# Two attentions and two expert layers on one core: where ScalarE empties the output bank of the second attention

**Trace summary.** How to read it: one execution, slowest core, us unless ns; L and a number is a source line. 1 busy time by engine, 2 the same in 40 slices (tenths; PEclk the granted TensorE clock), 3 DMA queues, 4 the chain that set the end, 5 groups by cost and what they waited for, 6 DMA issues and landing times. The chain is left out here.

```text
span 4849.3 us, 86388 instructions
## 1 busy us (share of the span) xinstructions
PE 4284.8 (88%) x30186; PEld 2269.7 (47%) x30186; DVE 3417.9 (70%) x7327; ACT 2918.7 (60%) x5516; POOL 1412.3 (29%) x1694
## 2 busy tenths in 40 slices
PE   7679999999999999968797859999999999965991
PEld 4345555555555555537464533333333333345661
DVE  5477777777777777737123869999999999935223
ACT  2247777777777777746111216888888888844110
POOL 3334444444444444416101851000000000016005
PEclk9769999999999999988898978999999999987996
DMA  6678888888888888836453762222222222233654
GB/s 207 213 234 261 263 269 253 263 261 267 264 260 263 271 252 260 260 104 206 148 178 117 275 197 53 69 63 65 69 67 67 63 65 69 51 116 105 182 177 153
DMA packets 589469, 846.55 MB, mean 175 GB/s; under 512 B 67896, under 2 KB 467248, under 8 KB 589081
## 3 DMA queue, kind: packets, MB, share of 16 engines
q1 hardware_dynamic: 576792, 808.74, 54.9%
q0 software_dynamic: 12288, 32.80, 2.2%
HBM read 466.57 MB, written 375.41 MB: 174 GB/s over the span
## 5 line engine op out<-in xcount | busy, mean ns | idle before, releaser
L893 ACT ACTIVATE Aa_probs<-Aa_pE 128x512 f32<-128x512 f32 x2048 | 1120.8, 605 | 446.3 <-PE Aa_pE L714 400.8
L818 DVE TENSOR_REDUCE Ba_nm<-Ba_pM 128x1 f32<-128x1024 f32 x1024 | 1236.1, 1221 | 88.9 <-PE Ba_pM L737 80.7
L893 ACT ACTIVATE Ba_probs<-Ba_pE 128x512 f32<-128x512 f32 x2048 | 1119.7, 595 | 195.2 <-PE Ba_pE L691 67.1
L821 DVE TENSOR_REDUCE Aa_mpart<-Aa_pM 128x1 f32<-128x512 f32 x1024 | 704.0, 688 | 384.1 <-PE Aa_pM L749 372.4
L749 PE MATMUL Aa_pM<-Aa_ks,Aa_qs 62*128 62x512 f32 (+3 forms) x2688 | 839.9, 397 | 5.6 <-DVE Aa_mpart L828 2.2
L737 PE MATMUL Ba_pM<-Ba_ks,Ba_qs 62*128 62x512 f32 x2048 | 757.9, 451 | 47.7 <-DMA Ba_ks<-kb_parts 44.0
L691 PE MATMUL Ba_pE<-Ba_qs,Ba_ks 64*128 64x512 f32 x2048 | 747.4, 444 | 0.0
L777 PE MATMUL Ba_pO<-Ba_probs,Ba_vals 128*32 128x256 f32 x8192 | 655.0, 391 | 60.2 <-ACT Ba_osb L914 59.8
L699 PE MATMUL Aa_pE<-Aa_qs,Aa_ks 64*128 64x512 f32 (+3 forms) x2048 | 648.2, 376 | 4.5 <-DMA Aa_qs<-maxima 2.8
L699 PEld LDWEIGHTS Aa_pE<-Aa_qs,Aa_ks 64*128 64x128 f32 x2048 | 336.2, 184 | 509.3 <-ACT Aa_probs L893 493.5
L777 PE MATMUL Aa_pO<-Aa_probs,Aa_vals 128*32 128x512 f32 x4096 | 545.8, 605 | 9.6 <-ACT Aa_probs L893 6.9
(11 more groups left out here) (247 smaller groups left out, 5032.0 us busy)
## 6 DMA issues: line engine op xcount, KB each, us to landing
Aa_bias<-relative_rows SPq DMA_DIRECT2D x512, 384.0 KB, 5.7
relative_rows<-Aa_relsb SPq DMA_DIRECT2D x512, 382.0 KB, 5.4
Aa_qs<-q_parts SPq DMA_DIRECT2D x384, 64.0 KB, 3.6
Aa_ks<-ka_parts SPq DMA_DIRECT2D x192, 128.0 KB, 5.9
Ba_qs<-q_parts SPq DMA_DIRECT2D x384, 64.0 KB, 2.3
Ba_ks<-kb_parts SPq DMA_DIRECT2D x192, 128.0 KB, 4.4
q_parts<-Ap_parts SPq DMA_DIRECT2D x32, 512.0 KB, 2.8
attended<-Aa_osb SPq DMA_DIRECT2D x64, 256.0 KB, 6.5
```

What stands on the lines that cost most here:

```text
L818: nc.vector.reduce_max(nm[:, u % 2, at:at + 1], both, AX.X, negate=True).then_inc(s["max_free"], 1)
L821: nc.vector.reduce_max(mpart[:, u % 2, at, 0:1], first, AX.X).then_inc(s["max_free"], 1)
L893: nc.scalar.activation(probs[:, g % 2, HEADS[n], :], pE[:, at_ring["s", g, n] % RING, :], ACT.Exp).then_inc(s["pe_free"], 1)
```

**Timings so far.**

| | before |
|---|---|
| median of 3 runs | 4859.62 us (4859.52 to 4865.02) |
| profiled execution | 4851.05 us, span 4849.3 us |
| PE busy in the span | 4284.8 us (88%) |
| VectorE busy | 3417.9 us (70%) |
| ScalarE busy | 2918.7 us (60%) |
| copies of `Ba_pO` | 64, median 580 ns, from 2959.0 to 4274.3 us |

**Reference program.**

```python
# x: (8, 1024, 256), f32; 16 heads of width 16
x = x + attn_a(layernorm(x))      # 4 key/value groups, bias by clipped distance
x = x + moe(layernorm(x))         # 32 experts, top 1, capacity 320
x = x + attn_b(layernorm(x))      # the second attention
x = x + moe(layernorm(x))
# attn_b, per batch entry:
q, k, v = proj(wq, bq), proj(wk, bk), proj(wv, bv)      # (16 heads, 1024, 16)
scores = einsum('bhqd,bhkd->bhqk', q, k) * scale
attn = softmax(scores, axis=-1)
out = einsum('bhqk,bhkd->bhqd', attn, v)
return out.reshape(B, L, D) @ wo.T + bo
```

**Change tried.** In the second attention the copy leaves its place behind the first exp of a unit's second step and goes to the first step, between the third and the fourth exp. In the loop that orders ScalarE's work that is three exps earlier. What the copy waits for, what it copies and what waits for it stay the same, and the first attention (`A`) keeps its order.

```diff
                 windows(([(LEAD_REL, 1, copy_relative)] if A else [])
-                        + [(0, 1, exp(0))] + ([] if A else [(-WIN - 1, WIN, copy_out)]) + [(0, 1, exp(1))]
-                        + ([(-WIN, WIN, copy_out)] if A else [])
-                        + [(0, 1, exp(2)), (0, 1, exp(3)), (LEAD_TURN, WIN, copy_max)])
+                        + [(0, 1, exp(0)), (0, 1, exp(1))]
+                        + ([(-WIN, WIN, copy_out), (0, 1, exp(2))] if A else [(0, 1, exp(2)), (-WIN, WIN, copy_out)])
+                        + [(0, 1, exp(3)), (LEAD_TURN, WIN, copy_max)])
```

**Forecast.** The prediction took TensorE to set the pace, with a hole at each unit boundary where it waits for the copy. Closing 0.43 us at each of 63 boundaries saves 27 us, from 4859.6 to about 4833 us, range 4812 to 4850.

**After the run.** The edit hardly moved the run time (-0.48%).

The median of five runs is 4833.36 us (4829.26 to 4848.33) against 4859.62 us before: ratio 0.9952, 95% interval 0.993 to 0.9975, so 12 to 34 us less.

What follows compares the result with a forecast made beforehand.

Steps and rivals of the forecast that it cites:

- TensorE's wait at the boundary sets the pace: At 63 unit boundaries TensorE waits about 0.95 us each, 59.8 us in all; neither ScalarE nor VectorE hides a shorter hole.
- the copy waits for the unit's last half-product: On ScalarE the moved copy waits for that product's end at 3522.64 and starts near 3522.68 instead of 3523.59.
- the fourth exp, now behind the copy, is what the half-product waits for: At the boundary the exp ends near 3523.74 and the half-product starts at 3523.84, leaving 0.5 to 0.6 us of hole.
- The sum: Over 63 unit boundaries, the half-product starts 0.43 us earlier at each: 27 us saved, 4859.6 to about 4833 us.
- the copy's start: On ScalarE, the copy starts 0.68 us after the unit's last half-product begins, near 3522.68.
- the exp behind it: On ScalarE, the fourth exp starts 0.46 us after the copy starts, near 3523.14.
- from the exp's start to the half-product: At the boundary, 0.70 us: the fourth exp takes 0.6 us and the half-product follows its end by 0.10.
- The way to a slower kernel: Last half-product's end reaches ScalarE over 0.5 us late; 0.15 us lost per boundary, about 4869 us; chance of slower 0.07.
- all 60 us could go: At the unit boundaries, the whole hole could close if the delayed fourth exp costs nothing; no separate chance given.

**Why the time fell, and how far the prediction held.**

The main cause: at each of 63 unit boundaries the first half-product with the values, on TensorE, waited 0.95 us for the copy of the output bank (59.8 us in all), since that copy stood on ScalarE behind an exp of the second step. With the copy two exps earlier (it now stands ahead of the fourth exp of the first step and the first exp of the second; the section on the change counts three) the same half-product waits 0.63 us for the fourth exp (40.4 us in all). The distance from copy to copy fell from 20.88 to 20.58 us, 63 x 0.30 = 19 us, and the timed median from 4859.6 to 4833.4 us (12 to 34 us less by the interval). TensorE's clock has no part in it: the granted clock was 1.00 from 3000 to 4200 us before and after. That it is the order on ScalarE is shown by moving the copy alone: behind the second exp 4882.8 us, behind the third (the change) 4833.4, behind the fourth 4811.6; behind the next step's first, as before, it was 4859.6 us, and 4858.5 in the runs beside the 4882.8 and the 4811.6.

Point by point:

- That TensorE's wait at the boundary sets the pace, with nothing behind it that hides a shorter one: held. The distance of two copies followed the hole: 0.97 and 20.88 us before, 0.64 and 20.58 after, 0.23 and 20.15 with the copy behind the fourth exp. VectorE's idle time at the boundary shrank in step, from 1.05 to 0.71 to 0.31 us. With the copy behind the second exp the half-product itself did not wait, as a score product ahead of it already had (0.77 us); there the time from a unit's last half-product to the next unit's first shows it: 2.43 us with a distance of 21.10, against 2.27, 1.93 and 1.54 in the three others.
- That the copy waits for the unit's last half-product and starts 0.68 us after that begins: held, 0.70 us.
- That the fourth exp, now behind the copy, is what the half-product waits for: held. The waits name the exp 64 times, and with the copy cut to 16 of 512 columns the exp came 0.42 us earlier, the hole fell from 0.64 to 0.22 us and the time to 4812.0 us. On lengths, the Trainium skill's page "ScalarE: Activation LUTs", section "What ACT_TABLE_LOAD costs", says that back-to-back activations overlap by about 93 ns. The trace agrees: two exps of 0.60 us in a row take 1.09 us, and an exp starts 0.49 us after a copy that takes 0.59.
- The sum missed: a hole closed by 0.43 us at each boundary, 27 us in all, was too much. Three small terms were low: the copy's start (0.68 forecast, 0.70 measured), the exp behind it (0.46 against 0.49), and from the exp's start to the half-product (0.70 against 0.74). Together that is 0.09 us, so the hole closed by 0.33 us in the boundary shown and 0.31 on average, 19 to 20 us, and 0.64 us of it were left where 0.5 to 0.6 were forecast.
- The time, forecast at 4833 us and measured at 4833.4, agrees better than the sum behind it, and that is luck. The stage itself gave 19 us by its trace; the other 7 us of the median's 26 lie within the spread of the runs, 4829 to 4848 us after and 4855 to 4865 before. Two sources of such a spread show in the traces, on instructions that the change leaves alone: some executions come to the first attention 11 us late, and from the first attention to the first expert layer one took 9 us longer.
- The way to a slower kernel, a half-product whose end reaches ScalarE over 0.5 us late, did not come about: the copy starts 0.06 us behind the end in the trace (3535.16 to 3535.22). A slower kernel by the mechanism named there, exps held up behind a waiting copy, does exist one place further ahead: with the copy behind the second exp ScalarE idled 0.98 us, the copies stood 21.10 us apart and the time was 4882.8 us; in its trace some 13 us of that come from a drop of the clock in the last unit.
- That all 60 us could go if the exp cost nothing was an upper bound that no place reached; the best one saved 47 us and kept 0.23 us of hole.

**What to carry to other kernels.**

Where an engine takes its instructions in the order of the program, as ScalarE does in these traces, a copy that frees a bank has two costs: what waits for the copy, and what stands behind it while the copy itself waits. Put it behind the last instruction that the same consumer also needs: here the half-product needs both the copy and the fourth exp, and exp first, copy next was better than the other order by 22 us in the medians (4811.6 and 4833.4 us) and by 27 us in the traces' stage (1269.6 and 1296.4 us). To size such a move, write out the three starts (the copy's releaser, the instruction behind the copy, the consumer) for each place from one boundary of the timeline, and multiply by the number of boundaries.

**What was not expected of the hardware.**

With the copy behind the second exp, the granted clock fell from 1.00 to 0.50 (2.4 to 1.2 GHz) in the last unit and stayed low to its end; that unit took 32.5 us, against 18.8 in the kernel before. Ahead of the fall TensorE had no maxima left to make and had just waited 0.78 us for an exp. In the kernel before, TensorE waited 0.93 us at the same boundary and the clock stayed at 1.00. The Trainium skill's page "TensorE: Matmul & The Clock Gate", section "What's actually happening", names these two clock speeds, and the trace shows both (1.00 and 0.50 of 2.4 GHz). Why the clock fell behind the one boundary and not behind the other stays open.

The first stretch of the kernel has two lengths: in three of the five traces the first copy of the first attention starts at 347.2 to 347.7 us, in two at 358.3 us, with a granted clock over the first 360 us of 0.79 (before) and 0.75 (after). That is 11 us that no change here touches, and over half of what the change saves.
